# Early fetch of token tiles, keys of two chunks first, spread feed-forward weight loads and a split last tile in an attention plus feed-forward kernel

### What is the reference?

```python
def _layernorm(x, axis=-1, eps=1e-5):
    m = jnp.mean(x, axis=axis, keepdims=True)
    v = jnp.var(x, axis=axis, keepdims=True)
    return (x - m) / jnp.sqrt(v + eps)
...
q = heads(hidden_states @ Wq.T + bq)
k = heads(hidden_states @ Wk.T + bk)
v = heads(hidden_states @ Wv.T + bv)
...
first_ctx = attend(qb[:, :, 0], k, v)[:, :, None]
...
band = jnp.concatenate([first_band, inner, last_band], axis=-1)
aw = jax.nn.softmax(band, axis=-1)
...
gate = jnp.einsum('bsd,hd->bsh', x, wg)   # wg = w_gate / 127, int32 weights, 3072 x 1024
up = jnp.einsum('bsd,hd->bsh', x, wu)
h = jax.nn.silu(gate) * up
return jnp.einsum('bsh,dh->bsd', h, wd)
...
x = x + _layernorm(_L0_attn_ref(_layernorm(x, axis=-1), ...), axis=-1)
x = x + _layernorm(_L0_ffn_ref(_layernorm(x, axis=-1), ...), axis=-1)
```

### What does the change do?

At the start, six token tiles instead of three are fetched at once (three of them into buffers that are free until later), GpSimd waits for the second of them before it issues any weight load, and the weights come in the order K, V, Q instead of V, K, Q. The prologue overlaps the statistics of a tile with the normalisation of the one before, puts every second normalisation on ScalarE, and projects K of chunks 0 and 1 ahead of V of chunk 0; the slots of chunk 0 therefore hold no K group. Between attention and feed-forward, the loads 8 to 11 of the gate and up weights and the twelve loads of the down weights are issued one by one in steps 2 to 17 of the first feed-forward chunk instead of all at once before it, and `ln_load` of a tile is issued in step 3 of the tile before it (that of tile number 4 in slot 61). The last output tile is computed by column halves, with the statistics of the first half taken while the second is computed, and its normalisation and store are split over two engines and two transfers on the SyncE queue.

```diff
@@ -176,7 +176,7 @@
                                        ALU.subtract, ALU.mult))
 
 
-    d_x = [Dma(nc, "d_x%d" % i) for i in range(3)]
+    d_x = [Dma(nc, "d_x%d" % i) for i in range(6)]
     d_xt = [Dma(nc, "d_xt%d" % i) for i in range(4)]
     d_wk = [Dma(nc, "d_wk%d" % i) for i in range(4)]
     d_wq = [Dma(nc, "d_wq%d" % i) for i in range(4)]
@@ -185,25 +185,38 @@
     d_bv = Dma(nc, "d_bv")
     d_as = [Dma(nc, "d_as%d" % i) for i in range(2)]
 
+    def x_at(t):
+
+        if t in (3, 4, 5):
+            return (xx[:, 0:DM], xx[:, DM:2 * DM], attn[:])[t - 3]
+        return xst[:, (t % 3) * DM:(t % 3 + 1) * DM]
+
     def x_load(t):
-        SY.need(tok.get(("xn", t - 3)))
-        tok["x", t] = d_x[t % 3].sig(sy.dma_start(
-            xst[:, (t % 3) * DM:(t % 3 + 1) * DM], x_in[t * 128:(t + 1) * 128, :]))
-
+        SY.need(tok.get(("xn", t - 6 if t < 9 else t - 3)))
+        tok["x", t] = d_x[t if t < 6 else t % 3].sig(sy.dma_start(
+            x_at(t), x_in[t * 128:(t + 1) * 128, :]))
+
+    for t in range(6):
+        x_load(t)
     tok["mhalf"] = DV.sig(dv.memset(mhalf, -0.5))
-    for t in range(3):
-        x_load(t)
     PO.need(PO.sig(po.memset(ident[:], 1.0)))
     tok["id"] = PO.sig(po.affine_select(ident[:], ident[:], [[-1, 128]], ALU.is_equal, 0.0,
                                         base=0, channel_multiplier=1))
+    tok["ones"] = PO.sig(po.memset(v_sb[:, 64:11 * VW:65], 1.0))
+
+    PO.need(tok["x", 1])
+
+    def w_load(name, d_w, w_sb, w_d, i):
+        tok[name, i] = d_w[i].sig(po.dma_start(
+            w_sb[:, i * 2048:(i + 1) * 2048].rearrange("p (u e) -> p u e", u=2),
+            w_d[2 * i:2 * i + 2].rearrange("u p e -> p u e")))
+
+    for i in range(4):
+        w_load("wk", d_wk, wk_sb, wk_d, i)
     for n in range(2):
         tok["wv", n] = d_wv[n].sig(po.dma_start(wv_sb[:, n * 4096:(n + 1) * 4096], wv_d[n]))
-    for name, d_w, w_sb, w_d in (("wk", d_wk, wk_sb, wk_d), ("wq", d_wq, wq_sb, wq_d)):
-        for i in range(4):
-            tok[name, i] = d_w[i].sig(po.dma_start(
-                w_sb[:, i * 2048:(i + 1) * 2048].rearrange("p (u e) -> p u e", u=2),
-                w_d[2 * i:2 * i + 2].rearrange("u p e -> p u e")))
-    tok["ones"] = PO.sig(po.memset(v_sb[:, 64:11 * VW:65], 1.0))
+    for i in range(4):
+        w_load("wq", d_wq, wq_sb, wq_d, i)
     d_small.sig(ac.dma_start(bqs, bq_d))
     t_small = d_small.sig(ac.dma_start(bk, bk_d))
     tok["bv"] = d_bv.sig(ac.dma_start(bv_rep[:], bv_d.to_broadcast([128, DM])))
@@ -212,14 +225,25 @@
 
 
     def ln1_a(t):
-        DV.need(tok["x", t])
-        tok["r0", t] = stats(3 + t % 2, xst[:, (t % 3) * DM:(t % 3 + 1) * DM], 1.0)
+        DV.need(tok["x", t], tok.get(("xn", t - 2)))
+        tok["r0", t] = stats(3 + t % 2, x_at(t), 1.0)
 
     def ln1_b(t):
-        DV.need(tok["r0", t], tok.get(("xTr", t - 2)))
-        tok["xn", t] = normalise(3 + t % 2, xn[:, (t % 2) * DM:(t % 2 + 1) * DM],
-                                 xst[:, (t % 3) * DM:(t % 3 + 1) * DM])
-        if t + 3 < NT:
+        k = 3 + t % 2
+        xn_t = xn[:, (t % 2) * DM:(t % 2 + 1) * DM]
+        if t < 8 and t % 2:
+
+            DV.need(tok["r0", t])
+            AC.need(DV.sig(dv.scalar_tensor_tensor(sc_(k, 2), mv_(k)[:, 0:1], -1.0, sc_(k, 1),
+                                                   ALU.mult, ALU.mult)), tok.get(("xTr", t - 2)))
+            tok["xn", t] = AC.sig(ac.activation(xn_t, x_at(t), AF.Identity, bias=sc_(k, 2),
+                                                scale=sc_(k, 1)))
+        else:
+            DV.need(tok["r0", t], tok.get(("xTr", t - 2)))
+            tok["xn", t] = normalise(k, xn_t, x_at(t))
+        if t < 3:
+            x_load(t + 6)
+        elif 6 <= t < NT - 3:
             x_load(t + 3)
 
     def xT_tile(t):
@@ -485,7 +509,7 @@
             x2T[:, (n % 2) * 4096:(n % 2 + 1) * 4096].rearrange(
                 "p (d k) -> p d k", d=8)[:, :, j * 128:(j + 1) * 128], xn2[:]))
 
-    ln_steps = (ln_load, ln_b, ln_c, ln_d, ln_e)
+    ln_steps = (ln_b, ln_c, ln_d, ln_e)
 
 
     casts = [(w[i], wb[i]) for w, wb in ((wgT_d, wgb_d), (wuT_d, wub_d), (wdT_d, wdb_d))
@@ -503,21 +527,22 @@
         tok["wf", i] = ffn_load(i, wu_sb, wub_d, d_wf)
 
 
-    ln1_a(0)
-    ln1_a(1)
-    ln1_b(0)
-    xT_pe(0)
-    v_n = 0
-    for t in range(1, 8):
-        if t + 1 < 8:
-            ln1_a(t + 1)
-        ln1_b(t)
-        xT_pe(t)
-        v_group(0, v_n % 4, v_n // 4)
-        v_n += 1
-    v_group(0, 3, 1)
-    for u in range(NU):
-        k_group(0, u)
+    for t in range(9):
+        if t < 8:
+            ln1_a(t)
+        if t >= 1:
+            ln1_b(t - 1)
+            xT_pe(t - 1)
+        if t >= 5:
+            k_group(0, t - 5)
+    for u in range(4):
+        k_group(1, u)
+    for c in (0, 1):
+        for u in range(4, NU):
+            k_group(c, u)
+    for n in range(2):
+        for j in range(4):
+            v_group(0, j, n)
     q_group(0, 0)
 
     slots = [(c, u) for c in range(NCH) for u in range(NU)]
@@ -528,7 +553,7 @@
             PO.need(tok["cast"], tok["k", 7, 7], tok["vmm", 7], tok["qmm", 6], tok["xT", NT - 1])
         scores(c, u, 0, 0)
         scores(c, u, 1, 1)
-        if more:
+        if more and c > 0:
             k_group(c + 1, u)
         if n + 1 < len(slots):
             q_group(*slots[n + 1])
@@ -549,8 +574,10 @@
                          ((ln1_b, 2), (xT_dma, 2), (ln1_a, 3)),
                          ((ln1_b, 3), (xT_dma, 3)), (), ())[u]:
                 f(t + j)
-        if 3 <= c < 7 and u != 1 and u < 6:
-            ln_steps[max(u - 1, 0)](c - 3)
+        if 3 <= c < 7 and u == 0 or n == 61:
+            ln_load(c - 3)
+        if 3 <= c < 7 and 2 <= u < 6:
+            ln_steps[u - 2](c - 3)
         for w, wb in casts[n * 9 // 7:(n + 1) * 9 // 7]:
             tok["cast"] = d_pc.sig(po.dma_start(wb, w))
         if not more:
@@ -558,23 +585,63 @@
             gate_up_load(u)
 
 
-    d_xr, d_out = Dma(nc, "d_xr"), Dma(nc, "d_out")
+    d_xr, d_out, d_end = Dma(nc, "d_xr"), Dma(nc, "d_out"), Dma(nc, "d_end")
+
+    def y_load(i):
+        t = tiles[i]
+        SY.need(tok.get(("out", i - 1)), tok["x1st", i])
+        return d_xr.sig(sy.dma_start(x1r[:], x1_d[t * 128:(t + 1) * 128, :]))
+
+    def y_scale():
+
+        DV.need(DV.sig(dv.tensor_scalar(sc_(2, 2), sc_(2, 1), S2, None, ALU.mult)))
+        return DV.sig(dv.scalar_tensor_tensor(sc_(2, 3), mv_(2)[:, 0:1], -1.0, sc_(2, 2),
+                                              ALU.mult, ALU.mult))
 
     def y_tail(i):
         t = tiles[i]
         ys = yp[:, (i % 2) * 1024:(i % 2 + 1) * 1024]
-        SY.need(tok.get(("out", i - 1)), tok["x1st", i])
-        t_x1 = d_xr.sig(sy.dma_start(x1r[:], x1_d[t * 128:(t + 1) * 128, :]))
+        t_x1 = y_load(i)
         DV.need(tok["y", i])
         DV.need(stats(2, ys, S2 * S2))
-        DV.need(DV.sig(dv.tensor_scalar(sc_(2, 2), sc_(2, 1), S2, None, ALU.mult)))
-        AC.need(DV.sig(dv.scalar_tensor_tensor(sc_(2, 3), mv_(2)[:, 0:1], -1.0, sc_(2, 2),
-                                               ALU.mult, ALU.mult)))
+        AC.need(y_scale())
         t_n = AC.sig(ac.activation(ys, ys, AF.Identity, bias=sc_(2, 3), scale=sc_(2, 2)))
         DV.need(t_n, t_x1)
         tok["yf", i] = DV.sig(dv.tensor_add(x1r[:], x1r[:], ys))
         PO.need(tok["yf", i])
         tok["out", i] = d_out.sig(po.dma_start(out_d[t * 128:(t + 1) * 128, :], x1r[:]))
+
+    def y_last(i):
+
+        t = tiles[i]
+        ys = yp[:, (i % 2) * 1024:(i % 2 + 1) * 1024]
+        t_x1 = y_load(i)
+        st, mv = st_(2), mv_(2)
+        for half in (0, 1):
+            cols = slice(half * 512, (half + 1) * 512)
+            for hc in range(NHC):
+                mm = te.matmul(ys[:, cols], hsw[:, hc * 512 + 384:(hc + 1) * 512],
+                               wd_sb[:, hc * DM + half * 512:hc * DM + (half + 1) * 512],
+                               start=(hc == 0), stop=(hc == NHC - 1))
+            DV.need(TE.sig(mm))
+            t_st = DV.sig(dv.bn_stats(st[:, half * 6:half * 6 + 6], ys[:, cols]))
+        DV.need(t_st)
+        DV.need(DV.sig(dv.bn_aggr(mv, st)))
+        PO.need(DV.sig(dv.tensor_scalar(sc_(2, 0), mv[:, 1:2], S2 * S2, EPS, ALU.mult, ALU.add)))
+        DV.need(PO.sig(po.tensor_tensor(sc_(2, 1), sc_(2, 0), mhalf, ALU.pow)))
+        t_s = y_scale()
+        AC.need(t_s)
+        t_n = AC.sig(ac.activation(ys[:, 512:1024], ys[:, 512:1024], AF.Identity,
+                                   bias=sc_(2, 3), scale=sc_(2, 2)))
+        DV.need(t_s)
+        DV.need(DV.sig(dv.tensor_scalar(ys[:, 0:512], ys[:, 0:512], mv[:, 0:1], sc_(2, 2),
+                                        ALU.subtract, ALU.mult)), t_x1)
+        for half in (0, 1):
+            cols = slice(half * 512, (half + 1) * 512)
+            SY.need(DV.sig(dv.tensor_add(x1r[:, cols], x1r[:, cols], ys[:, cols])))
+            tok["out", i] = d_end.sig(sy.dma_start(out_d[t * 128:(t + 1) * 128, cols],
```

(24 more changed lines are left out.)

### What does the profiler show before the change?

One profiled execution on the slowest core, in us unless ns is written; L12 is line 12 of the kernel. 1 busy time (PEld: TensorE's weight loads), 2 busy tenths in 40 slices (PEclk: granted clock), 3 DMA queues, 4 the chain that ended last, 5 costly groups with the idle time before them and its releaser, 6 DMA issues.

```text
span 1652.1 us, 26236 instructions; the slowest of 8 cores (1643.4 to 1652.1 us)
## 1 busy us (share of the span) xinstructions
PE 1560.1 (94%) x9440; PEld 770.9 (47%) x9440; DVE 735.2 (44%) x1327; ACT 451.7 (27%) x562; POOL 295.4 (18%) x805
## 2 busy tenths in 40 slices
PE   2699999999999983999999999999999999999997
PEld 1345555555555551444444444444444444444443
DVE  3245655657565442543443443443443443443213
ACT  1255555555555550111111111111111111111111
POOL 3022333334332343001001001001001001001001
PEclk9799999999999997999999999999999999999999
DMA  9535756587764469223223223223223223232002
GB/s 187 119 74 107 125 109 132 132 157 145 137 111 103 91 211 326 93 77 115 89 77 115 89 77 115 90 77 115 90 77 115 90 77 115 89 77 89 13 1 90
DMA packets 130352, 178.41 MB, mean 108 GB/s; under 512 B 65456, under 2 KB 97200, under 8 KB 128816
## 3 DMA queue, kind: packets, MB, share of 16 engines
q1 hardware_dynamic: 110624, 98.59, 22.8%
q0 software_dynamic: 19168, 77.61, 18.6%
q10 hardware_dynamic: 432, 0.53, 0.1%
HBM read 136.85 MB, written 69.21 MB: 125 GB/s over the span
## 4 chain that ended last, share of the span: by engine, by line
PE 92%; DMA 3%; DVE 2%; issue 1%; ACT 1%; POOL 0%; DVEq 0%; SPq 0%; POOLq 0%; ACTq 0%
PE ps L650 20%; PE ps L598 20%; PE ps L588 20%; PE ps L269 14%; PE ps L299 7%; PE ps L344 4%; PE ps L370 3%; PE ps L367 2%; PE ps L394 1%; DMA attn_d<-ast 1%; DMA xst<-x_in 1%; PE ps L416 1%; DMA attn<-attn_d 1%; ACT pb L350 0%; PE ps L239 0%
## 5 line engine op out<-in xcount | busy, mean ns | idle before, releaser
L598 PE MATMUL ps<-x2T,wu_sb 128*128 128x512 bf16 x1536 | 364.5, 380 | 26.5 <-DVE hsw L604 26.5
L588 PE MATMUL ps<-x2T,wg_sb 128*128 128x512 bf16 x1536 | 363.7, 380 | 1.2 <-DVE gacc L403 1.2
L650 PE MATMUL ps<-wd_sb,hsw 128*128 128x512 bf16 x1536 | 332.8, 379 | 0.0
L350 ACT ACTIVATE pb<-ps 128x1024 bf16<-128x1024 f32 (+2 forms) x256 | 243.1, 1005 | 237.7 <-PE ps L344 237.7
L604 DVE TENSOR_TENSOR hsw<-ps,sgb 128x512 bf16<-128x512 f32 x192 | 132.7, 691 | 310.3 <-PE ps L598 310.2
L602 ACT ACTIVATE sgb<-ps 128x512 bf16<-128x512 f32 x192 | 114.7, 598 | 538.1 <-PE ps L588 500.1
L598 PEld LDWEIGHTS ps<-x2T,wu_sb 128*128 128x128 bf16 x1536 | 150.5, 98 | 208.4 <-issue 28.6
L588 PEld LDWEIGHTS ps<-x2T,wg_sb 128*128 128x128 bf16 x1536 | 150.4, 98 | 182.9 <-issue 3.1
L650 PEld LDWEIGHTS ps<-wd_sb,hsw 128*128 128x128 bf16 x1536 | 150.3, 98 | 181.2
L172 POOL TENSOR_TENSOR small<-small 128x1 f32<-128x1 f32 x128 | 76.1, 594 | 801.2 <-DVE small L170 801.2
L357 POOL MEMSET pb<- 64x128 bf16 x488 | 111.8, 229 | 303.2 <-ACT pb L350 243.9
(11 more groups left out here) (67 smaller groups left out, 1075.9 us busy)
## 6 DMA issues: line engine op xcount, KB each, us to landing
xst<-x_in SPq DMA_DIRECT2D x32, 512.0 KB, 5.0
attn<-attn_d SPq DMA_DIRECT2D x32, 512.0 KB, 4.2
xx<-x_in SPq DMA_DIRECT2D x32, 512.0 KB, 4.9
x_d<-xx POOLq DMA_DIRECT2D x32, 512.0 KB, 3.0
x1r<-x_d SPq DMA_DIRECT2D x32, 512.0 KB, 3.5
out<-x1r POOLq DMA_DIRECT2D x32, 512.0 KB, 3.0
attn_d<-ast SPq DMA_DIRECT2D x58, 256.0 KB, 4.1
wgb_d<-wgT POOLq DMA_DIRECT2D x24, 256.0 KB, 5.2
```

Of the source, the lines that this page charges most:

```text
L350: s_free[buf] = tok["p", c, u, i] = AC.sig(ac.activation(pu[:, :, lo:hi], sp.rearrange("p (h e) -> p h e", h=2)[:, :, lo:hi], AF.Exp))
L588: mm = te.matmul(gp[:, p2], wg_sb[:, hc * 1024 + dc * 128:hc * 1024 + (dc + 1) * 128], xTn[:, dc * 512:(dc + 1) * 512], start=(dc == 0), s ...
L598: mm = te.matmul(upp[:, p2], wu_sb[:, hc * 1024 + dc * 128:hc * 1024 + (dc + 1) * 128], xTn[:, dc * 512:(dc + 1) * 512], start=(dc == 0), ...
L650: mm = te.matmul(ys[:, half * 512:(half + 1) * 512], hsw[:, hc * 512 + tt * 128:hc * 512 + (tt + 1) * 128], wd_sb[:, hc * DM + half * 512: ...
```

### How long did it take before?

| | us |
|---|---|
| time, median of 3 (1648.66 to 1652.18) | 1649.27 |
| profiled execution, its own time | 1653.25 |
| span of its slowest core (core 7; the others from 1643.4) | 1652.1 |
| TensorE busy in that span | 1560.1 (94%) |
| VectorE busy | 735.2 (44%) |
| ScalarE busy | 451.7 (27%) |
| GpSimd busy | 295.4 (18%) |
| share of TensorE in the chain of work that ended last | 92% |
| granted TensorE clock, mean of the core | 0.981 of full |

### What was predicted before the run?

The prediction took TensorE to bound the kernel nearly everywhere; gains of 18 (start), 14 (slots of chunk 0), 27 (middle) and 2 us (end) summed to 61 us, giving 1588 us, range 1577 to 1602.

### Did it help?

New time over old: 0.9745, so faster.

The changed kernel takes 1608.0 us, the median of its undisturbed executions of 1607.18 and 1608.83 us (two of four executions were disturbed on one die, and the comparison leaves them out). The ratio to the kernel before is 0.9745, 95% interval 0.9722 to 0.9769: 42 us faster (38 to 46). The forecast was 1588 us, with a range from 1577 to 1602.

A forecast was written before the change was run, and what follows sets the result against it.

The forecast's parts named there:

- Middle: Between attention and feed-forward: TensorE's 26.5 us wait for VectorE's product goes, with about 1 us of low clock; 27 us gained.
- the pace of the token tiles at the start: Prologue: first tile at 8 us, then about 2.5 us a tile instead of 4.5 by overlap, last transposes at 28 us.
- the low clock after the gap: Behind TensorE's wait between attention and feed-forward: about 1 us of slow running would go with the wait.
- Slots of chunk 0: Eight attention slots where TensorE is dense: each loses one K group of 1.73 us, 14 us gained.
- Start of the first slot: End of the prologue: slots begin from about 70 us instead of 88.6, 18 us earlier.
- What follows the last transposes: End of the prologue: 21 groups, 36 us at 1.73 us each, plus 5 us for some at the low clock.
- End: Last matmul to span's end, 9.4 us: half the statistics, half the ScalarE pass and GpSimd's issue leave; 2 us gained.
- The rival named in the prediction: Prologue groups at 3.42 us, slots near 110 us, wait between attention and feed-forward merely moves: 1654 us; chance of slower 0.01.

### Why was the prediction wrong?

The main cause of the measured gain is the middle. Before the change TensorE stood 26.5 us between attention and feed-forward and ran the two groups behind the wait in 3.57 and 2.57 us instead of 1.73; after it, it does not stand at all. Wait and slow groups are 29.2 us, and the stretch from the first gate group to the last matmul is 29.2 of the 44.3 us by which the profiled span shrank (1652.1 to 1607.8). By time the kernel is 42 us faster (ratio 0.9745, 0.9722 to 0.9769), where 61 us had been forecast. The step that failed is the pace of the token tiles at the start: the last transposes were put at 28 us and began at 49.1.

**Middle, forecast 27 us, measured 29.2: right.** The mechanism was seen rightly (VectorE stands in program order before a tile whose fetch is late and slowed by a flood of weight loads, and TensorE's operand is behind it). Too small was the low clock after the gap, put at 1 us; the two slow groups cost 2.7. With only the tile fetch moved forward the stretch was 20.1 us shorter and TensorE still waited 7.6 us; with only the loads spread it was 14.8 us shorter and TensorE waited 10.1 us. The parts overlap, and both are needed. The flood also held an attention store for 13 us. With the loads spread and the fetch left in its place, the following fetches took 15 to 17 us: they stood on their queue behind a transposing transfer that took 15 to 17 us itself. The changed kernel issues them ahead of that transfer, and they took 6 to 9 us among the same loads; that the place in the queue makes this difference is read from the traces and was not tested alone. The Trainium skill, DMA: Bandwidth & Descriptors, section Issuing engines are not separate DMA queues, says that transfers share the same 16 DMA engines whoever issues them. The traces agree: the same store took 14.3 us among the loads from GpSimd and 2.3 us without them.

**Slots of chunk 0, forecast 14 us, measured 13.4: right, but no saving of its own.** The eight K groups taken out of these slots stand in the prologue instead, and the prediction counted them there too, among the groups behind the last transposes. With the eight groups put back into the slots the first slot began 14.2 us earlier and the time stayed (ratio 0.9740 against 0.9745). Eight groups at 1.73 us cost the same in either dense place. Start and slots together, forecast 32 us, brought 13.

**Start of the first slot, forecast 18 us earlier, measured 0.4 later: the step that failed.** The prediction took a landing at 20.7 us for that of the first tile, though it was the third's: the first transposes of the kernel before started at 12.8 us, so there was little to win by an early first tile. It then put the first tile at 8 us and the last transposes at 28 us, by an estimated 2.5 us a tile. They started at 49.1 us; before the change it was 67.8. So the tile phase did become 18.6 us shorter, but 11 more groups, 19 us, now stand behind it. What follows the last transposes was sized well (forecast 41 us, measured 39.9 with 22 groups at 1.73 us). Two new waits, both made by the change, stood in the tile phase:

- GpSimd, told to wait for the second tile, issued ten weight loads from 9.85 to 16.87 us, just when it should have computed the first inverse deviation; the first transposes started at 18.66 us, 5.9 us later than before the change. Before, those issues were over by about 9 us, before the first inverse deviation was due at 10.1 us. With the issues placed between the inverse deviations, the first slot came 4.6 us earlier, and the kernel took 1603.9 us. The Trainium skill, DMA: Bandwidth & Descriptors, section Issuing engines are not separate DMA queues, calls an issuing sequencer's time usually small relative to the transfer. It was here, 0.6 to 0.8 us each against 9.7 us and more until a load had landed, but it lay on the path.
- Every second normalisation had gone to ScalarE, behind the copy of the transposed tile and the evictions of a K group. TensorE waited 10.8 us in four waits for it, VectorE 9.5 us in three (the statistics of a tile wait for the normalisation of the tile two before it, and the next normalisation on VectorE stands behind them), and two of the K groups in between took 3.4 us. With all eight on VectorE, the last transposes started at 37.3 us, the first slot came 11.9 us earlier (10.9 of it by the pace of the tiles), and the kernel took 1598.0 us. Moving work off VectorE lost time, since VectorE needs 2.8 us a tile, while the ring through ScalarE needed up to 6.8.

With the weight loads placed between the inverse deviations and all normalisations on VectorE, the first slot came 14.4 us earlier, at 74.6 us, and the kernel took 1594.5 us (ratio 0.9660, 0.9643 to 0.9678). That is 4.6 us later than the forecast 70 us. The last transposes began at 34.8 us and not at 28, and 39.8 us followed instead of 42. Nearly all of the delay is at the head: statistics began at 11.0 us, behind a bias vector, those of two tiles come ahead of the first normalisation at 14.6 us, and the tiles after it came 2.8 us apart, near the 2.5 forecast.

**End, forecast 2 us, measured 2.1: right.** From the last matmul to the end of the last addition 5.0 us pass instead of 5.9, and behind it 2.3 instead of 3.5, where the store is no longer issued by GpSimd. No run took this part alone.

**The rival named in the prediction,** all 25 groups of the prologue at the low clock and the middle wait moved to the next tile, did not occur: 22 of the groups took 1.73 us, and TensorE waited for no later tile. While TensorE had gaps a K group took 3.43 us; in the two kernels where it was dense from 27 to 29 us on, the second one already took 1.73.

### What carries over to other kernels?

When work is reordered, follow one item through every engine that it touches, the small operations too: a 0.6 us operation on the engine that issues the transfers can wait for 7 us of issues, and work given to a less busy engine waits for all that stands ahead of it there. A group moved from one stretch where the matrix engine is dense to another costs the same; only idle time filled is gained. Where a fetch feeds an engine that works in program order, its issue time and what is in flight beside it both count, and, as the traces suggest, what stands ahead of it on its queue; here an earlier fetch alone, or spread loads alone, left 8 to 10 us of a wait of 26.5 us.

### What did the runs show of the hardware?

- The granted clock of the windows did not show the slow groups of the changed kernel's prologue: the row below says 1.00 for 30 to 40 us, while its K group took 3.43 us, twice the 1.73 us of the dense stretch. The kernel before shows 0.67 for 40 to 50 us and 0.57 for 50 to 60 us, with groups of 3.43 and 3.42 us, but 1.00 for 20 to 30 us, where a group took 3.42 us too. The duration of a group is the safer witness here. The Trainium skill, TensorE: Matmul & The Clock Gate, section What's actually happening, tells of the two levels of 1.2 and 2.4 GHz and of activity that releases the upper one. The durations agree (3.43 to 1.73 is a ratio of 2.0), the granted clock of this window does not.

```profile
30.00:40.00 10.00, 5.44 (x27) 2.64 (x25) 4.63 (x11) 4.12 (x5) 1.65 (x2) 1.00 1.02 203
```

- A store of 256 KB took 2.0 to 2.3 us with little beside it, and 8 to 14 us beside a flood of twenty loads of 512 KB each.
- A fetch of 512 KB right behind a transposing transfer on its queue landed 1.3 us after it among weight loads (17.0 us for the transfer, 16.8 for the fetch) and 2.0 us after it in a quiet stretch (3.1 and 3.8 us). Ahead of it, among weight loads, a fetch took 8.9 us and the transfer 15.2.
